# Perceiver kernel: all query products before the absorption, with 24 staging slots in dead buffers

## The edit

All eight query products run first, and then the 32 pieces are absorbed. The ring of 6 staging slots becomes 24 separate slots, 18 of them in the buffers of the query weights, their halves and the transposed input, and 6 in that of the raw key weights. PSUM banks for absorption go from 4 to 8 in turn. The first three context tiles are loaded and split inside the prologue, between pieces 16, 20 and 24. GpSimd splits pieces 0 to 15 of batch 0 in the prologue and 16 to 31 at the start of the main loop, and unit 1 waits for it. The stores stay on SyncE, in the prologue's block. The diff, cut to its core:

```diff
@@ build @@
+        M["s_ct_hi"], M["s_ct_lo"] = sem("ct_hi_ready"), sem("ct_lo_ready")
@@ prologue: memory, semaphores, staging @@
-    RING, QRING = 6, 4
-    (w_raw, wq_hi, wq_lo, wk_hi, wk_lo, xt_hi, xt_lo, x), end_of_run = mem.run(mem.offset["scores"], (
+    RING = 24
+    OWN = 8
+    (wk_hi, wk_lo, w_raw, wq_hi, wq_lo, xt_hi, xt_lo, x), end_of_run = mem.run(mem.offset["scores"], (
+        ("wk_hi", [P, J, D], F32R), ("wk_lo", [P, J, D], F32R),
         ("wq_raw", [P, C, INNER], F32), ("wq_hi", [P, C, INNER], F32R), ("wq_lo", [P, C, INNER], F32R),
-        ("wk_hi", [P, J, D], F32R), ("wk_lo", [P, J, D], F32R),
         ("xt_hi", [P, C, ROWS], F32R), ("xt_lo", [P, C, ROWS], F32R), ("x_pro", [P, RT, D], F32)))
-    wk_raw = mem.put("wk_raw", [P, J, D], F32, at=mem.offset["nat_raw"])
-
-    q_hi = mem.put("q_pair_hi", [P, QRING, ROWS], F32R, at=mem.offset["aq_raw"])
-    q_lo = mem.put("q_pair_lo", [P, QRING, ROWS], F32R, at=mem.offset["aq_raw"] + 4 * QRING * ROWS)
-    stage = mem.put("stage", [P, RING, NB, 2, SQ], F32, at=mem.offset["nat_lo"])
-    (gamma, beta), _ = mem.run(mem.offset["ostage"] + 8 * D, (("gamma", [P, D], F32), ("beta", [P, D], F32)))
-    assert end_of_run <= mem.offset["nat_lo"] and 8 * QRING * ROWS <= mem.offset["ostage"] + 8 * D - mem.offset["aq_raw"]
+    (wk_raw, gamma, beta), _ = mem.run(mem.offset["nat_lo"], (
+        ("wk_raw", [P, J, D], F32), ("gamma", [P, D], F32), ("beta", [P, D], F32)))
+    q_hilo = mem.put("q_pairs", [P, J, 2, ROWS], F32R, at=mem.offset["ct_hi"])
+    assert end_of_run <= mem.offset["nat_lo"] and mem.offset["ostage"] + 4 * C * HALF == mem.offset["ct_hi"] + 8 * J * ROWS
+    SLOT = 4 * NB * 2 * SQ
+    behind_wk = [mem.offset["wq_raw"] + SLOT * i for i in range(18)]
+    slots = behind_wk[12:] + behind_wk[5:12] + behind_wk[:5] + [mem.offset["nat_lo"] + SLOT * i for i in range(6)]
+    stage = [mem.put(f"stage{i}", [P, NB, 2, SQ], F32, at=slots[i]) for i in range(RING)]
...
-    s_st = M["s_stage_st"] = [sem(f"stage_stored{i}") for i in range(RING)]
+    s_st = [sem(f"stage_stored{i}") for i in range(OWN)]
+    s_st_rest = sem("stage_stored_rest")
+    M["stage_stores"] = [(s, 16 * (J * C // RING + (i < J * C % RING))) for i, s in enumerate(s_st)] + [(s_st_rest, 16 * (RING - OWN))]
     s_b0 = sem("batch_0_split_step")
 
     def staged(eng, n, e):
         eng.wait_ge(s_ab, 2 * n + e + 1)
         if n >= RING:
-            eng.wait_ge(s_st[n % RING], 16 * (n // RING))
+            eng.wait_ge(s_st[n - RING], 16)
             eng.wait_ge(s_b0, 2 * (n - RING + 1))
-        src = banks[(2 * n + e) % 4].rearrange("p (b q) -> p b q", q=SQ)
-        out = stage[:, n % RING, :, e, :]
+        elif n >= RING - 6:
+            eng.wait_ge(s_wt_lo, J)
+        src = banks[(2 * n + e) % 8].rearrange("p (b q) -> p b q", q=SQ)
+        out = stage[n % RING][:, :, e, :]
         ins = eng.tensor_copy(out, src) if e else eng.activation(out, src, ACT.Copy)
         ins.then_inc(s_stage[e], 1)
+
+    CT_AT = [4 * C, 5 * C, 6 * C]
+    rawt_tile = lambda k: rawt[:, k, :].rearrange("p (c n) -> p c n", c=C)
+
+    def split_batch_0(pool, n):
+        j, c = n // C, n % C
+        for s in s_stage:
+            pool.wait_ge(s, n + 1)
+        src = stage[n % RING][:, 0, :, :].rearrange("p h q -> p (h q)")
+        cols = slice(2 * SQ * j, 2 * SQ * (j + 1))
+        pool.tensor_copy(M["aq_hi"][:, c, cols], src).then_inc(s_b0, 1)
+        pool.wait_ge(s_b0, 2 * n + 1)
+        pool.tensor_tensor(M["aq_lo"][:, c, cols], src, M["aq_hi"][:, c, cols], ALU.subtract).then_inc(s_b0, 1)
+
+    M["split_batch_0"], M["s_b0"] = split_batch_0, s_b0
 
@@ prologue, SyncE @@
+            for k in range(3):
+                sp.dma_start(rawt[:, k, :], A["ctx_t"][0, k, :, :, :].rearrange("p c n -> p (c n)")).then_inc(M["s_rawt"][k], 16)
+            for k in range(3):
+                sp.dma_start(nat_raw[:, k, :], A["ctx_1024"][0, k * P:(k + 1) * P, :]).then_inc(M["s_nat"][k], 16)
             for n in range(J * C):
                 j, c = n // C, n % C
-                if n == (J - 3) * C + 1:
-                    sp.wait_ge(s_wt_lo, J)
-                    for k in range(3):
-                        sp.dma_start(rawt[:, k, :], A["ctx_t"][0, k, :, :, :].rearrange("p c n -> p (c n)")).then_inc(M["s_rawt"][k], 16)
                 sp.wait_ge(s_stage[0], n + 1)
                 sp.wait_ge(s_stage[1], n + 1)
+                stored = s_st[n % RING] if n % RING < OWN else s_st_rest
                 sp.dma_start(dram["absorbed"][:, :, c, 2 * SQ * j:2 * SQ * (j + 1)].rearrange("b p n -> p b n"),
-                             stage[:, n % RING, 1:NB, :, :].rearrange("p b h q -> p b (h q)")).then_inc(s_st[n % RING], 16)
+                             stage[n % RING][:, 1:NB, :, :].rearrange("p b h q -> p b (h q)")).then_inc(stored, 16)
 
@@ prologue, GpSimd @@
-            for n in range(J * C):
-                j, c = n // C, n % C
-                for s in s_stage:
-                    pool.wait_ge(s, n + 1)
-                src = stage[:, n % RING, 0, :, :].rearrange("p h q -> p (h q)")
-                cols = slice(2 * SQ * j, 2 * SQ * (j + 1))
-                pool.tensor_copy(M["aq_hi"][:, c, cols], src).then_inc(s_b0, 1)
-                pool.wait_ge(s_b0, 2 * n + 1)
-                pool.tensor_tensor(M["aq_lo"][:, c, cols], src, M["aq_hi"][:, c, cols], ALU.subtract).then_inc(s_b0, 1)
+            for n in range(J * C // 2):
+                split_batch_0(pool, n)
 
@@ prologue, VectorE @@
-                dve.scalar_tensor_tensor(out=q_lo[:, j % QRING, :], in0=banks[4 + j % QRING],
-                                         scalar=DH ** -0.5, in1=q_hi[:, j % QRING, :],
+                dve.scalar_tensor_tensor(out=q_hilo[:, j, 1, :], in0=banks[4 + j % 4], scalar=DH ** -0.5, in1=q_hilo[:, j, 0, :],
                                          op0=ALU.mult, op1=ALU.subtract).then_inc(s_q_lo, 1)
 
             def wk_low(j):
                 dve.wait_ge(s_wt_hi, j + 1)
                 dve.tensor_tensor(wk_lo[:, j, :], wk_raw[:, j, :], wk_hi[:, j, :], ALU.subtract).then_inc(s_wt_lo, 1)
 
-            for j in range(2):
+            for j in range(J):
                 q_low(j)
                 wk_low(j)
-            for j in range(J):
-                for c in range(C):
-                    staged(dve, j * C + c, 1)
-                    if c == 1 and j + 2 < J:
-                        wk_low(j + 2)
-                if j + 2 < J:
-                    q_low(j + 2)
+            for n in range(J * C):
+                staged(dve, n, 1)
+                if n in CT_AT:
+                    k = CT_AT.index(n)
+                    dve.wait_ge(M["s_ct_hi"], k + 1)
+                    dve.tensor_tensor(M["ct_lo"][:, k, :, :], rawt_tile(k), M["ct_hi"][:, k, :, :], ALU.subtract).then_inc(M["s_ct_lo"], 1)
 
@@ prologue, ScalarE @@
-                if j >= QRING:
-                    act.wait_ge(s_ab, 2 * C * (j - QRING + 1))
-                act.activation(q_hi[:, j % QRING, :], banks[4 + j % QRING], ACT.Copy,
-                               scale=DH ** -0.5).then_inc(s_q_hi, 1)
+                act.activation(q_hilo[:, j, 0, :], banks[4 + j % 4], ACT.Copy, scale=DH ** -0.5).then_inc(s_q_hi, 1)
 
             for c in range(C):
                 act.wait_ge(s_xt, RT * (RT - 1) + c + 1)
                 act.activation(xt_hi[:, c, :], banks[c], ACT.Copy).then_inc(s_xt_hi, 1)
-            for j in range(2):
+            for j in range(J):
                 q_high(j)
                 wk_high(j)
-            for j in range(J):
-                for c in range(C):
-                    staged(act, j * C + c, 0)
-                    if c == 1 and j + 2 < J:
-                        wk_high(j + 2)
-                if j + 2 < J:
-                    q_high(j + 2)
+            for n in range(J * C):
+                staged(act, n, 0)
+                if n in CT_AT:
+                    k = CT_AT.index(n)
+                    act.wait_ge(M["s_rawt"][k], 16)
+                    act.activation(M["ct_hi"][:, k, :, :], rawt_tile(k), ACT.Copy).then_inc(M["s_ct_hi"], 1)
 
@@ prologue, TensorE @@
             def absorb(n):
                 j, w = n // C, slice(n % C * P, (n % C + 1) * P)
-                out = [banks[(2 * n + e) % 4] for e in range(2)]
+                out = [banks[(2 * n + e) % 8] for e in range(2)]
                 rows = [slice(DH * e, DH * (e + 1)) for e in range(2)]
                 for e in range(2):
-                    if n >= 2:
-                        pe.wait_ge(s_stage[e], n - 1)
-                    pe.matmul(out[e], wk_hi[rows[e], j, w], q_hi[rows[e], j % QRING, :], start=True, stop=False)
+                    if n >= 4:
+                        pe.wait_ge(s_stage[e], n - 3)
+                    pe.matmul(out[e], wk_hi[rows[e], j, w], q_hilo[rows[e], j, 0, :], start=True, stop=False)
                 for e in range(2):
```

(58 more changed lines are left out.)

## The program it belongs to

```python
xn = layernorm(layernorm(x), ln_gamma, ln_beta)
q = (xn @ w_q).reshape(B, SQ, 16, 64)
k, v = split(context @ w_kv)                 # 16 heads of 64
scores = einsum('bqhd,bkhd->bhqk', q * SCALE, k)
attn = softmax(scores)
out = einsum('bhqk,bkhd->bqhd', attn, v) @ w_out + b_out
x = x + out * tanh(gate)
x = x + self_attention(layernorm(x))
x = x + ffn(layernorm(x))
```

## Where the time went without the edit

| what | before |
|---|---|
| median of three runs | 1512.67 us |
| profiled execution, its own time | 1512.17 us |
| span in the trace | 1510.0 us |
| TensorE busy | 1383.9 us (92%) |
| VectorE busy | 992.8 us (66%) |
| ScalarE busy | 714.3 us (47%) |
| GpSimd busy | 644.0 us (43%) |
| mean granted TensorE clock | 0.96 |

### Its profile

One profiled execution on the slowest core, in us unless ns is written; L12 is line 12 of the kernel. 1 busy time (PEld: TensorE's weight loads), 2 busy tenths in 40 slices (PEclk: granted clock), 3 DMA queues, 4 the chain that ended last, 5 costly groups with the idle time before them and its releaser, 6 DMA issues. The chain is left out here.

```text
span 1510.0 us, 21040 instructions
## 1 busy us (share of the span) xinstructions
PE 1383.9 (92%) x6306; PEld 1095.1 (73%) x6306; DVE 992.8 (66%) x1373; ACT 714.3 (47%) x1216; POOL 644.0 (43%) x491
## 2 busy tenths in 40 slices
PE   4979799999999999999989999999999998887258
PEld 3667578888888888888878878887888786665133
DVE  5545975756666665666547676667667675695976
ACT  3434654554455445544544355435543533462545
POOL 2411962554346434634454347334723441242510
PEclk9989999999999999999999999999999998998559
DMA  5863324251435244333423353325233526785000
GB/s 180 254 194 98 106 74 138 91 167 54 134 108 154 73 121 132 111 111 98 147 79 104 98 161 100 111 97 174 80 111 109 169 77 205 259 254 135 0 1 28
DMA packets 117568, 184.83 MB, mean 122 GB/s; under 512 B 11512, under 2 KB 48888, under 8 KB 117504
## 3 DMA queue, kind: packets, MB, share of 16 engines
q1 hardware_dynamic: 109312, 163.65, 34.7%
q0 software_dynamic: 7040, 19.40, 5.3%
q10 hardware_dynamic: 1152, 1.05, 0.2%
HBM read 149.99 MB, written 36.70 MB: 124 GB/s over the span
## 5 line engine op out<-in xcount | busy, mean ns | idle before, releaser
L82 PE MATMUL psum<-aq_hi,ct_hi 128*128 128x512 f32 (+1 forms) x832 | 328.6, 395 | 18.4 <-DVE ct_lo L530 18.4
L82 PE MATMUL psum<-p_hi,nat_hi 128*128 128x512 f32 (+1 forms) x832 | 331.5, 398 | 5.8 <-DVE ostage L583 5.8
L83 PE MATMUL psum<-aq_lo,ct_hi 128*128 128x512 f32 (+1 forms) x832 | 327.0, 393 | 0.0
L84 PE MATMUL psum<-p_hi,nat_lo 128*128 128x512 f32 (+1 forms) x832 | 326.9, 393 | 0.0
L83 PE MATMUL psum<-p_lo,nat_hi 128*128 128x512 f32 (+1 forms) x832 | 326.7, 393 | 0.0
L84 PE MATMUL psum<-aq_hi,ct_lo 128*128 128x512 f32 (+1 forms) x832 | 326.3, 392 | 0.0
L598 POOL TENSOR_TENSOR acc<-scores,acc 128x512 f32<-128x512 f32 (+1 forms) x176 | 275.2, 1564 | 87.5 <-ACT scores L500 78.3
L545 DVE TENSOR_TENSOR mx<-scores,mx 128x512 f32<-128x512 f32 (+1 forms) x176 | 139.1, 790 | 189.4 <-ACT scores L495 189.4
L495 ACT ACTIVATE scores<-psum 128x512 f32<-128x512 f32 (+1 forms) x208 | 124.4, 598 | 287.0 <-PE psum L84 286.9
L564 DVE TENSOR_TENSOR p_lo<-scores,p_hi 128x512 fp32r<-128x512 f32 (+1 forms) x208 | 179.7, 867 | 103.4 <-ACT p_hi L507 56.6
L500 ACT ACTIVATE scores<-scores 128x512 f32<-128x512 f32 (+1 forms) x208 | 129.5, 630 | 198.4 <-DVE scores L557 198.0
(11 more groups left out here) (189 smaller groups left out, 1395.7 us busy)
## 6 DMA issues: line engine op xcount, KB each, us to landing
rawt<-in_ctx_t SPq DMA_DIRECT2D x208, 256.0 KB, 2.8
nat_raw<-in_ctx SPq DMA_DIRECT2D x96, 256.0 KB, 2.8
ctx_sums<-ostage POOLq DMA_DIRECT2D x16, 1024.0 KB, 7.6
aq_raw<-in_L_ffn_w SPq DMA_DIRECT2D x64, 256.0 KB, 3.0
sums_raw<-ctx_sums SPq DMA_DIRECT2D x32, 512.0 KB, 5.5
absorbed_q<-stage SPq DMA_DIRECT2D x32, 448.0 KB, 4.5
aq_raw<-absorbed_q SPq DMA_DIRECT2D x56, 256.0 KB, 3.5
w_quantised<-w_out SPq DMA_DIRECT2D x24, 128.0 KB, 2.8
```

What stands on the lines that cost most here:

```text
L82: mm(out, wh, xh, start=first, stop=False)
L83: mm(out, wh, xl, start=False, stop=False)
L84: return mm(out, wl, xh, start=False, stop=last)
```

## Timing with the edit

Change in run time: +0.73%.

The kernel after takes 1522.71 us (median of four, 1520.64 to 1523.72) against 1513.05 us for the kernel before (median of four, 1511.22 to 1514.76). The ratio on record is 1.0073, 95% interval 1.0057 to 1.009; the two medians by themselves are 9.66 us, 0.64%, apart. It is slower. The profiled execution has a span of 1519.0 us against 1510.0, so the two traces show 9.0 us of the difference.

The account below looks back on a forecast made before the run. Bound first by TensorE, then by the store queue closing the prologue: first piece near 47 us plus 3.1 plus 31 x 1.61 lands at 100, TensorE restarts near 96, 6.4 us later; 1519.0 us, 8 in 10 between 1513.0 and 1523.0.

Parts of the forecast that it names:

- the block's end belongs to SyncE: End of the prologue's block: all engines meet there, and SyncE's run of store issues, lasting until 87.73 us, holds TensorE's start.
- transfers hold the issues: SyncE's store issues in the prologue: held by the transfers, 0.40 us as a rule, up to 1.90, 5.7 us to landing.
- the strongest way to the other side: Prologue's block: issues not held by transfers, block ends near 74.5 us, TensorE restarts 15 us sooner, 1497 us; faster given 0.15.
- The transfer pace: Stores closing the prologue: about 285 GB/s with nothing else queued, so 0.459 MB takes 1.61 us.
- the term for the first store: Prologue: first piece staged near 47 us against 33.2 before, after 0.7 us of matmuls and 0.69 us of copy.
- the later end of the products: Query products in the prologue: 27 of 96 matmuls done by 30 us, other 69 at 0.222 us each, ending at 45.3.
- the forecast restart: TensorE's start of unit 0 after the prologue: near 96 us, 6.4 us later than 89.56.
- The clock after the gap: TensorE after the prologue's idle gap: clock runs low for about 5.5 us either way, granted clock 0.71 in 90 to 100 us.
- GpSimd's second half of the split: Half of the split moved to unit 0: costs GpSimd 14 us beside some 35 us of scores, off the path.
- Absorption itself: Prologue with 24 slots: 32 pieces at 0.87 us each, so TensorE finishes absorption near 73 us.
- TensorE's idle gap: TensorE between absorption and unit 0: about 23 us idle instead of 7.5.

## Looking back

### Why the prediction was right in direction and too small

**The main cause.** The kernel became 0.7% slower (1522.71 us against 1513.05) because its prologue cannot end before SyncE has issued the last of 32 stores, and the change makes the first store wait for all query products. First store: 33.2 us before, 48.70 after. From there 14.7 MB leave at 283 GB/s, 1.62 us a store, and the last issue ends at 97.62 us against 87.73. TensorE starts the scores of unit 0 at 98.08 against 89.56, 8.5 us later, out of 9.0 us between the traces. From the first value product on, the two traces take the same time (1338.6 us before, 1338.9 after). With the same stores, half of them issued in the next block, TensorE started at 71.81 us and the kernel took 1490.13 us, 1.4% under the kernel before on the same chip. With the stores cut to three batches of seven and all left in the block, it started at 71.62 us and took 1489.48 us. With six of the 32 pieces absorbed and stored among the query products, it started at 95.13 us and took 1516.71 us.

**That the block's end belongs to SyncE**, whose last store issue all engines wait for, was forecast and held. Before the change TensorE's idle 7.46 us carried the label of VectorE's split of the first context tile. That split waits for ScalarE, which had waited 4.93 us for the end of the block and began at 88.15, 0.4 us behind SyncE's last issue. After the change the trace says so itself: TensorE was idle for 29.16 us behind the block's line.

**That transfers hold the issues** (a store's issue takes long only while earlier stores are still moving) held, and with it fell the strongest way to the other side, by which the block would end with the last copy into staging: that copy ended at 70.1 us, the block at 97.6. The median issue grew from 0.40 us to 1.50 while the bytes stayed the same, and fell to 0.36 with fewer bytes. The Trainium skill ("DMA: Bandwidth & Descriptors", section "Issuing engines are not separate DMA queues") calls the sequencer's time to start a DMA usually small against the DMA itself. The trace with the smaller stores agrees, with 0.36 us an issue against 2.6 us to landing. Where stores are queued faster than they drain, the trace of the kernel after does not: 1.50 us an issue, against 1.62 us of transfer.

**The transfer pace**, 1.61 us a store, was measured at 1.62 and 1.63. From the start of the first issue to the end of the last took 48.92 us; the forecast had them from 47 to 95.6, so 48.6.

**The step that failed: the term for the first store was mis-sized. Put near 47 us, it came at 48.70.** The sum had the query products end at 45.3, and added 0.7 us for the matmuls of piece 0 and 0.69 us for one copy. The products took until 46.0. The matmuls of piece 0 were done near 47.0, and ScalarE began to copy its half at 47.11. But VectorE works in order, and ahead of its half stood the low parts of the last query pair and of the last key weights, so that it began at 47.93. The timeline of the kernel after, 43 to 53 us:

```profile
45.98 0.50 PE L416 MATMUL psum<-q_pairs,wk_hi 64*128 64x512 f32 x2
...
46.55 0.40 PE L420 MATMUL psum<-q_pairs,wk_lo 64*128 64x512 f32 x2
...
46.72 0.69 DVE L341 SCALAR_TENSOR_TENSOR q_pairs<-psum,q_pairs 128x512 fp32r<-128x512 f32 x1 [1.43 <-ACT q_pairs L374]
...
47.11 1.17 ACT L253 ACTIVATE stage<-psum 128x512 f32<-128x512 f32 x2
...
47.33 0.68 DVE L346 TENSOR_TENSOR wk_lo<-wk_raw,wk_hi 128x512 fp32r<-128x512 f32 x1
...
47.93 5.47 DVE L253 COPY stage<-psum 128x512 f32<-128x512 f32 x9
```

So the wait for VectorE, which the sum put at nothing, was worth some 0.9 us, and the later end of the products 0.7. Everything behind the first store moves with it, so these 1.7 us are most of the 2.1 us by which the forecast restart (96) missed the measured one (98.08).

That the end of the products was missed by only 0.7 us is in part luck. The forecast counted 27 of the 96 query products as done by 30 us, from busy stretches of the kernel before; the timeline of that kernel has 23 started by then. The kernel after had started 26, as its first products already ran 0.23 us apart, where those before ran 0.43 us apart until 27.40.

**The clock after the gap** was taken as the same in both kernels, about 5.5 us at half clock. In these two traces it was not. After 29 us of idleness TensorE ran 7 matmuls some 0.43 us apart, from 98.08 to 101.20, and then at full pace; before, after 7.5 us, it ran 14 of them, from 89.56 to 95.70. At 0.20 us a matmul that gives the kernel after 1.4 us back, and unit 1 began only 7.1 us later than before. The two levels, 0.50 and 1.00 of the granted clock, are those that the Trainium skill gives ("TensorE: Matmul & The Clock Gate", section "Part 1: The HAM clock gate"), 1.2 GHz after idleness and 2.4 GHz in work. The 1.4 us were lost again: after an idle 2.05 us at the start of unit 1 the granted clock fell once more, to 0.50 from 139 to 142 us, while before, after 2.01 us in the same place, it stayed at 1.00. The first value product came 8.7 us later than before. The start of unit 1 and the first value product, after and then before:

```profile
137.33 0.47 PE L82 MATMUL psum<-aq_hi,ct_hi 128*128 128x512 f32 x1 [2.05 <-DVE ct_lo L539]
180.15 0.39 PE L82 MATMUL psum<-p_hi,nat_hi 128*128 128x512 f32 x1
```

```profile
130.21 0.50 PE L82 MATMUL psum<-aq_hi,ct_hi 128*128 128x512 f32 x1 [2.01 <-DVE ct_lo L530]
171.43 0.40 PE L82 MATMUL psum<-p_hi,nat_hi 128*128 128x512 f32 x1
```

The same stretch of the clock, after (139 to 141 us) and before (131 to 134 us):

```profile
139.00:140.00 1.00, 1.00 (x4) 0.81 (x3) 0.00 (x0) 0.00 (x0) 0.00 (x0) 0.50 0.93 346
140.00:141.00 1.00, 1.00 (x4) 0.71 (x3) 0.00 (x0) 0.00 (x0) 0.00 (x0) 0.50 0.81 270
```

```profile
131.00:134.00 3.00, 3.00 (x17) 2.48 (x16) 0.36 (x1) 0.73 (x2) 0.00 (x0) 1.00 0.79 233
```

**What was off the path stayed there.** GpSimd's second half of the split ran from 98.1 to 113.6 us (15.5 us, forecast 14) beside unit 0, and nobody on TensorE waited for it. Absorption itself did get faster, about 0.71 us a piece from 46.0 to 68.9 us instead of the 0.87 forecast, and ended near 69 us, where 73 was forecast and 82 measured before. All of that turned into waiting: TensorE's idle gap was 29 us, not 23.

**Size.** The forecast of 1519.0 us was 3.7 under the median, and by the ratio (1.0073 times 1512.67 is 1523.7) the time lies just over its upper end of 1523. The forecast took the 6.4 us by which it moved TensorE's restart as the whole change in time. The restart moved by 8.5 us, the late first store being 1.7 us of the 2.1 us missed, and that is all but 0.5 us of the 9.0 us between the traces. The 0.7 to 2 us beyond the traces (9.66 us between the medians, 11.0 by the ratio) lie within the scatter of single executions, 3 us here, and no run tells them apart.

### What to carry to other kernels

Where a block closes with a meeting of all engines, the engine that issues bulk transfers belongs to the critical path even if nobody needs its data yet: count bytes over bandwidth from the first issue, and compare that with when the last compute ends. More staging slots free the producer, not the block; with the stores bound by the queue, either start them sooner (six of 32 brought 3.5 us here) or move the tail of their issues past the end of the block, between the loads of the next. A speed-up ahead of such a meeting is worth having only together with that second step: here the order and the slots alone cost 0.7%, and with 16 issues moved they gained 1.4%. Moving the issues was not tried in the kernel before. There the last copy into staging ended at 83.3 us and the last issue at 87.73, so an estimate from its trace gives that step alone some 4.4 us ahead of unit 0, where both together started unit 0 17.8 us sooner (71.81 against 89.56).

### What the runs showed of the hardware

Stores alone and loads mixed with stores do not drain at the same pace. The transfers of the kernel after in 72 to 98 us (stores alone), then of the kernel with 16 stores behind the block in 78 to 96 us (one store behind each context tile's load):

```profile
DMA packets 14611, 7.36 MB, mean 283 GB/s; under 512 B 256, under 2 KB 14610, under 8 KB 14610
```

```profile
DMA packets 8849, 6.16 MB, mean 342 GB/s; under 512 B 275, under 2 KB 7713, under 8 KB 8847
```

The DMA engines are shown as full in both, at 283 and 342 GB/s. Loads alone, in 25 to 29 us of the kernel after, moved 395 GB/s in mean. The stores move pieces of 512 bytes, the size that the Trainium skill ("DMA: Bandwidth & Descriptors", section "Specifications") gives as the least for line rate. Here that grain, as a store, had 283 GB/s against 395 for coarser loads; whether grain or direction makes the difference was not tried.

The granted clock fell to half in idle gaps of 7.5, 22.75 and 29 us, but not in gaps of 2.70 and 2.52 us, after which the first matmuls ran 0.23 to 0.3 us apart. The length of the gap alone does not decide it: behind the idle 2.0 us at the start of unit 1, of the same length in all five kernels (2.01 to 2.06 us), the clock fell to 0.50 in two of them (the kernel after, and the one with 16 stores behind the block) and stayed at 1.00 in three. Nor did the return to full clock follow the length of the gap: it took 6.1 us after 7.5 us, 6.1 us after 22.75 us and 3.1 us after 29 us. Each is one trace, so how much of this changes between executions of one kernel is not shown.
